# First layer's expert bias: from a selection product of TensorE to four Gelu activations of ScalarE

## The edit

The product that put the chosen expert's bias into the hidden bank ahead of the up products is dropped in the first layer. Gelu of a block becomes four activations of 128 columns, each with its own bias column, as the second layer has it. ScalarE therefore reads the expert's number of each block in the first layer too, and waits once for the numbers ahead of the scan.

```diff
             def block_gelu(l, b, expert):
                 at = l * WORKED + b
-                en = expert(b) if l == 1 else None
+                en = expert(b)
                 e.wait_ge(s_l1, at + 1)
                 if at >= FR:
                     e.wait_ge(s_l2, at - FR + 1)
-                if l == 1:
-                    for c in range(HC):
-                        ins = e.activation(hid_f[:, b % FR, c * P:(c + 1) * P], ph[:, b % 2, c * P:(c + 1) * P], ACT.Gelu,
-                                           bias=b1[:, col(en * HC + (NE * HC + c))])
-                else:
-                    ins = e.activation(hid_f[:, b % FR, :], ph[:, b % 2, :], ACT.Gelu)
+                for c in range(HC):
+                    ins = e.activation(hid_f[:, b % FR, c * P:(c + 1) * P], ph[:, b % 2, c * P:(c + 1) * P], ACT.Gelu,
+                                       bias=b1[:, col(en * HC + (l * NE * HC + c))])
                 ins.then_inc(s_gelu, 1)
...
-                        blocks_tick(0, tick)
+                        blocks_tick(0, tick, chosen_of)
...
+            e.wait_ge(s_eid, 1)
+            chosen_of = experts_of(e)
             for g in range(GROUPS):
                 scan_group(g, due)
...
             def block_up(l, b, expert):
...
-                if l == 0:
-                    e.matmul(ph[:, b % 2, :].rearrange("p (c t) -> p c t", c=HC), b1_parts[:, :],
-                             chosen[:, bass.ds(en * HC + l * NE * HC, HC)].unsqueeze(2).to_broadcast([P, HC, P]),
-                             start=True, stop=False)
                 for c in range(HC):
                     w = bass.ds(en * HID + (l * NE * HID + c * P), P)
                     o = ph[:, b % 2, c * P:(c + 1) * P]
-                    e.matmul(o, w1h[:, w], xh, start=(l == 1), stop=False)
+                    e.matmul(o, w1h[:, w], xh, start=True, stop=False)
                     e.matmul(o, w1h[:, w], xl, start=False, stop=False)
-                    ins = e.matmul(o, w1l[:, w], xh, start=False, stop=(l == 1 or c == HC - 1))
+                    ins = e.matmul(o, w1l[:, w], xh, start=False, stop=True)
                 ins.then_inc(s_l1, 1)
```

## What the kernel has to compute

```python
xn = _layernorm(x)
# first layer, scan:   A_bar = exp(delta[..., None] * A); h_t = A_bar * h_(t-1) + Bx; y = sum(C_sel * h) + D_param * x
# first layer, experts (8 experts, top 2, hidden 512):
probs = softmax(xt @ gate_w.T)
top_w, top_i = top_k(probs, 2);  top_w = top_w / (top_w.sum() + 1e-09)
h = jnp.einsum('td,ndh->tnh', xt, w1) + b1
h = jax.nn.gelu(h, approximate=False)
out_all = jnp.einsum('tnh,nhd->tnd', h, w2) + b2
x = x + scan(xn) + experts(xn)
# second layer: the same pattern with linear attention and its own eight experts
```

## The kernel as it stood

| | before |
|---|---|
| median of 3 runs | 805.55 us (803.88 to 805.56) |
| the profiled execution, its time | 805.68 us |
| its span | 803.9 us |
| TensorE busy | 606.2 us (75%) |
| VectorE busy | 663.8 us (83%) |
| ScalarE busy | 505.5 us (63%) |
| GpSimd busy | 470.2 us (58%) |
| mean granted TensorE clock | 0.87 |

### One profiled run, no edit

The page is one execution under the profiler, slowest core; times in us unless marked ns, Lnnn a source line. Parts: engine busy times, 40 slices in busy tenths (PEclk is TensorE's granted clock), DMA queues, the critical chain, the costliest instruction groups (busy, mean ns, idle before and its releaser), DMA issues.

```text
span 803.9 us, 16142 instructions
## 1 busy us (share of the span) xinstructions
PE 606.2 (75%) x4525; PEld 453.4 (56%) x4525; DVE 663.8 (83%) x1027; ACT 505.5 (63%) x1118; POOL 470.2 (58%) x490
## 2 busy tenths in 40 slices
PE   3772365788889889899998997448887888887860
PEld 2541122366656656666676897346766766766650
DVE  6899999998978888798879599997776877878727
ACT  2685797286665848665753346758676475664735
POOL 3322687668776778878786404054665656665540
PEclk9666599899999999999999656569899999999995
DMA  8413333544454445545447613011111111111119
GB/s 226 157 44 131 88 96 110 128 121 135 123 134 109 120 130 123 129 118 141 122 114 193 168 53 92 15 36 28 38 35 37 39 38 37 36 44 37 34 48 288
DMA packets 68945, 78.25 MB, mean 97 GB/s; under 512 B 10785, under 2 KB 43911, under 8 KB 68865
## 3 DMA queue, kind: packets, MB, share of 16 engines
q1 hardware_dynamic: 54176, 57.25, 26.1%
q0 software_dynamic: 9088, 17.72, 8.3%
q10 hardware_dynamic: 5600, 2.24, 1.0%
HBM read 62.23 MB, written 15.86 MB: 97 GB/s over the span
## 4 chain that ended last, share of the span: by engine, by line
PE 25%; DVE 11%; ACT 8%; issue 6%; another core or an unknown queue 3%; DMA 2%; ACTq 2%; POOL 0%; SPq 0%; DVEq 0%; POOLq 0%
PE po L991 6%; PE pb L991 4%; PE ph L975 3%; ACT arena L719 3%; PE pb L944 2%; PE ph L977 2%; PE ph L976 2%; PE pb L1068 2%; PE pb L1107 1%; ACT work L831 1%; DMA big<-results 1%; DVE arena L325 1%; DVE pb L1441 1%; ACT L831 1%
## 5 line engine op out<-in xcount | busy, mean ns | idle before, releaser
L555 POOL DMA_INDIRECT results<-res,pair_of x142 | 146.7, 1033 | 111.2 <-ACT res L730 68.2
L549 POOL DMA_INDIRECT xrow<-rows,row_of x142 | 139.6, 983 | 52.3 <-issue 28.3
L975 PE MATMUL ph<-xrT,w1h 128*128 128x128 f16 x568 | 116.1, 227 | 21.0 <-ACT arena L719 11.3
L991 PE MATMUL po<-w2f,arena 128*128 x856 | 126.0, 291 | 1.4 <-issue 1.2
L976 PE MATMUL ph<-xrT,w1h 128*128 128x128 f16 x568 | 114.6, 225 | 4.3 <-issue 4.2
L977 PE MATMUL ph<-xrT,w1l 128*128 128x128 f16 x568 | 114.6, 224 | 4.2 <-issue 4.2
L944 PE MATMUL pb<-work,idf 128*128 128x512 f32 x214 | 115.2, 628 | 3.1 <-DVE work L1460 2.3
L1441 DVE TENSOR_TENSOR_SCAN work<-decay,pb 128x512 f32<-128x512 f32 x86 | 104.4, 1214 | 14.4 <-PE pb L944 14.4
L719 ACT ACTIVATE arena<-ph,b 128x128 f32<-128x128 f32 x284 | 82.2, 386 | 48.0 <-remote 25.6
L991 PEld LDWEIGHTS po<-w2f,arena 128*128 128x128 f32 x856 | 107.1, 196 | 4.2 <-issue 2.3
L1433 DVE TENSOR_TENSOR pb<-work,pb 128x512 f32<-128x512 f32 x128 | 87.2, 687 | 5.7 <-remote 3.3
(11 more groups left out here) (255 smaller groups left out, 1405.7 us busy)
## 6 DMA issues: line engine op xcount, KB each, us to landing
work<-c_rows SPq DMA_DIRECT2D x64, 256.0 KB
c_ring<-c_rows SPq DMA_DIRECT2D x64, 256.0 KB
decay<-in_w SPq DMA_DIRECT2D x16, 256.0 KB, 4.4
w2f<-in_w SPq DMA_DIRECT2D x8, 512.0 KB, 6.8
rows<-rows SPq DMA_DIRECT2D x16, 256.0 KB, 2.2
decay<-results SPq DMA_DIRECT2D x16, 256.0 KB, 3.7
big<-results SPq DMA_DIRECT2D x16, 256.0 KB, 4.8
xrow<-rows,row_of POOLq DMA_INDIRECT x142
```

What stands on the lines that cost most here:

```text
L549: e.indirect_dma_start(xrow[:, b % XR, :], None, rows_dram[l], bass.IndirectOffsetOnAxis(row_of[:, b:b + 1], 0)).then_inc(s_row[b % XR], 16)
L555: e.indirect_dma_start(res_dram[l], bass.IndirectOffsetOnAxis(pair_of[:, b:b + 1], 0), res[:, b % RR, :], None, bounds_check=NRES - 1, oob ...
L975: e.matmul(o, w1h[:, w], xh, start=(l == 1), stop=False)
L991: ins = e.matmul(o, hid_f[:, b % FR, c * P:(c + 1) * P], w2f[:, bass.ds(en * HID + (l * NE * HID + c * D), D)], start=False, stop=(c == HC ...
```

## A guess before measuring

VectorE was taken to set the pace, with TensorE holding it up at places; about 5.5 us of idle back, some 1 us from the last group, half a microsecond given back: 6 us less, 799.5 us, range 791 to 808 us.

## On the chip

The kernel now needs 0.68% more time.

| | before | after |
|---|---|---|
| median, 14 runs each, same chip | 804.53 us | 809.21 us |
| ratio to before, 95% interval | | 1.0068 (1.0048 to 1.0089) |
| the profiled execution: time, span | 805.68, 803.9 us | 811.13, 809.4 us |
| TensorE busy | 606.2 us | 599.4 us |
| VectorE busy | 663.8 us | 663.8 us |

The kernel became slower by about 5 us; 6 us less had been forecast. First the groups of the kernel after, 180 to 400 us, as in the earlier trace rows.

What follows compares the result with a forecast made beforehand.

Steps and rivals of the forecast that it cites:

- VectorE sets the pace: First layer's scan, 180 to 400 us: VectorE bounds it, with TensorE holding it up at places, 21.5 us of idle together.
- dropping the product saves 14 to 35 us of TensorE time: Selection product leaves every block: 0.2 to 0.5 us of 0.64 us goes, 14 to 35 us over 71 blocks.
- 6.5 us without the longer Gelu: Forecast gains: about 5.5 us of VectorE idle and some 1 us from the last group, before half a microsecond given back.
- the quarter of VectorE's 21.5 us of idle time: Scans and result copies, 180 to 400 us: a quarter of VectorE's idle time comes back, about 5.5 us.
- its wait for VectorE's result copy: TensorE waits 11.9 us for the result copy, so part of its gain only lengthens that wait.
- ScalarE absorbs the four activations: Gelu in the scan: ScalarE waited 34.9 us for the up products there, so it absorbs 29 us more work.
- ScalarE gets more work ... 0.54 us more a block: Gelu as four activations takes 1.14 us against 0.60, which is 29 us more over 53 blocks in the stretch.
- a slower outcome by a late Gelu that stalls TensorE: ScalarE runs full through successive bursts, Gelu comes late, TensorE holds the scan: about 812 us; slower by over 0.2%, chance 0.20.
- 0.1 us a block: Delay per block assumed for the slower outcome with a late Gelu, giving about 812 us.
- two ticks lie between Gelu and its use: In the scan, Gelu's result is needed only two ticks later; given beside ScalarE's absorbing the longer Gelu.

## Afterwards

### Why the prediction was wrong

**What sets the pace in the scan, and what the product is worth.** The prediction held that VectorE sets the pace, that dropping the product saves 14 to 35 us of TensorE time, and that a part of it comes through. With the product dropped alone the kernel took 0.9964 of the time before (0.9931 to 0.9997), some 3 us. The direction was right and the size, 6.5 us without the longer Gelu, about double. The term that was too large is the quarter of VectorE's 21.5 us of idle time between 180 and 400 us: in that run this idle time was 22.8 us, so nothing of it came back there. Part of TensorE's saving went where it was said to go, into its wait for VectorE's result copy, which grew from 11.9 to 17.4 us in the same stretch.

**ScalarE absorbs the four activations.** Right, as far as the interval tells. Four of 128 columns took 1.14 us against 0.60 us, and with the product kept and four activations on a fixed bias column the kernel took 0.9991 of the time before (0.9955 to 1.0028). The Trainium skill, "ScalarE: Activation LUTs", section "What ACT_TABLE_LOAD costs", gives an activation with a bias pointer 280 ns and 0.833 ns a column, by an estimate 387 ns for 128 columns; the trace agrees with 381 ns. The same section of the Trainium skill gives a table load 1283 ns; the trace has 1283 ns for each.

**The step that failed** is the sentence "ScalarE gets more work ... 0.54 us more a block": it counted the activations and priced everything else of the move to ScalarE at nothing. The change also gives ScalarE's sequencer a read of the expert's number for each block (0.27 us), a register instruction (0.15 us) and the address of the bias column, none of which is busy time of the engine. **This work of the sequencer ahead of Gelu is the main cause of the outcome.** The first of three comparisons shows it, on one chip, and the two others, which set ratios from different comparisons side by side, agree. With reads, arithmetic and the product all there the kernel took 820.35 us, with the product and a fixed column 810.33 us. With the product dropped and the column fixed the ratio to before was 0.9968 (0.9935 to 1.0000), where the change had 1.0068 (1.0048 to 1.0089). And with the same instructions, each number read one block earlier while the Gelu before it runs, the ratio was 0.9993 (0.9971 to 1.0015). The size for the change itself is less sure: on a third chip its ratio was 1.0027 (0.9990 to 1.0063).

The place where this work is seen is behind each burst of two table loads and four decays. The sequencer has just waited there, so nothing hides the read: before Gelu ScalarE is idle for 0.73 us, where it is 0.03 us with no read and a fixed column. That these gaps are the main part of the cost is not shown.

**Where the lateness is felt.** The prediction saw a slower outcome by a late Gelu that stalls TensorE, at 812 us, and gave slower 0.20. A late Gelu was right, and the time was near by luck: the prediction laid the blame on the amount of ScalarE work, which by itself cost nothing measurable, and took 0.1 us a block from no row. It also held that two ticks lie between Gelu and its use, which looks at the down products alone. The stall is at the up products, which come ahead of the down products in the same tick and need the hidden bank back; only two banks exist. In the kernel after TensorE waited 1.95 us there behind the last burst (2.07 us in a second profile of it), with the fixed column 0.74 us. Over fifteen scan steps around it the two profiles of the kernel after took 45.7 and 45.8 us, 42.7 us was taken before and 42.2 us with the reads ahead, a difference of 3 us in one place. But with the reads in place and a fixed column the wait (2.00 us) and the fifteen steps (45.7 us) were the same, while the ratio was 1.0007 (0.9976 to 1.0038), so this place alone does not carry the loss.

**What stays open.** How the loss divides between reads behind bursts, reads elsewhere and address arithmetic. A single read behind each burst, on top of the fixed column, gave 1.0001 (0.9977 to 1.0025), so that gap alone is not shown to bring the loss. Taking away only the address arithmetic gave 1.0007 (0.9976 to 1.0038), moving only the reads behind bursts 1.0009 (0.9977 to 1.0041), beside 1.0027 (0.9990 to 1.0063) for the kernel after on that chip; the intervals overlap. One reading, argued and not shown, is that the delays add up and cost only past the slack of the two banks; with the reads behind bursts moved ahead TensorE still waited 1.66 us for Gelu at the place above. A fall of the granted clock behind TensorE's wait was seen in the first profile of the kernel after and not in the second, which was as slow over the same piece, so it is not needed for the loss.

### What to carry to other kernels

Cost a new instruction with a register in its address by the sequencer's work too: the read of the value, its register instructions and the address, and look where the program order puts them relative to the waits. Read values one item ahead, behind work already issued and ahead of the next wait; here, with that move, the ratio to before was 0.9993, where the change had 1.0068 in its first comparison and 1.0027 in its second. And an engine with a third of its time idle is not safe ground for latency: ask which of its outputs comes latest, and which bank or buffer that holds.

### What the runs showed of the hardware

- A read of one integer by ScalarE's sequencer took 277 ns in the median (273 to 477), the register instruction behind it 152 ns, and a register instruction for an address 46 ns. None counts as busy time. Behind a wait, the read with its register work delayed the next activation by 0.60 us and the address by 0.10 us; with the read moved behind a Gelu that was still running, 0.13 us of idle time was left in place of 0.73 us.
- Four activations of 128 columns with addresses from registers follow each other as closely as with fixed ones: 1.14 us for the group in both.
- 37 us more of ScalarE's busy time, 505.5 to 542.6 us, cost nothing measurable (ratio 0.9991, 0.9955 to 1.0028, with the product kept), while the sequencer's reads and addresses, no busy time at all, cost 9 to 10 us in the kernel with the product.
